# Turning the order of the weight chunks from group to group, and moving the first splits of the down projection into the last step of stage one

**Profile.** How to read it: one execution, slowest core, us unless ns; L and a number is a source line. 1 busy time by engine, 2 the same in 40 slices (tenths; PEclk the granted TensorE clock), 3 DMA queues, 4 the chain that set the end, 5 groups by cost and what they waited for, 6 DMA issues and landing times.

```text
span 1263.6 us, 23056 instructions
## 1 busy us (share of the span) xinstructions
PE 1208.8 (96%) x7104; PEld 1080.5 (86%) x7104; DVE 780.2 (62%) x1380; ACT 527.1 (42%) x1001; POOL 119.1 (9%) x207
## 2 busy tenths in 40 slices
PE   5899999899999999999999999978999999999997
PEld 4678888788888788888778888878999999999997
DVE  6766677766677776666776677545445454454543
ACT  4544444544444544444444444343333333343332
POOL 5222100001100000100000000010211112111110
PEclk8899999899999999999999999998999999999999
DMA  6598655766566568557556777375545455555530
GB/s 197 156 288 240 193 164 141 204 210 187 163 176 173 161 181 248 149 160 196 157 166 190 213 210 215 101 225 164 178 151 154 143 170 175 150 156 150 168 119 35
DMA packets 114493, 220.29 MB, mean 174 GB/s; under 512 B 26434, under 2 KB 68546, under 8 KB 114370
## 3 DMA queue, kind: packets, MB, share of 16 engines
q1 hardware_dynamic: 104960, 193.56, 52.8%
q0 software_dynamic: 8544, 23.60, 5.7%
q10 hardware_dynamic: 866, 1.66, 0.4%
HBM read 172.57 MB, written 46.14 MB: 173 GB/s over the span
## 4 chain that ended last, share of the span: by engine, by line
PE 86%; DVE 4%; ACT 3%; DMA 3%; issue 2%; SPq 2%; POOL 1%; POOLq 0%; ACTq 0%; DVEq 0%
PE ps L959 15%; PE ps L960 15%; PE ps L961 14%; PE ps L971 9%; PE ps L1105 6%; PE ps L1109 5%; PE ps L1113 4%; PE ps L1112 4%; PE ps L1107 4%; PE ps L1114 4%; PE ps L989 2%; ACT xo_hi L402 1%; DMA xst<-xg 1%; DVE xo_lo L659 1%; DVE w_lo L659 1%
## 5 line engine op out<-in xcount | busy, mean ns | idle before, releaser
L959 PE MATMUL ps<-xo_hi,w_hi 128*128 128x512 f32 x896 | 359.8, 402 | 24.0 <-DVE v L735 13.4
L960 PE MATMUL ps<-xo_lo,w_hi 128*128 128x512 f32 x896 | 354.8, 396 | 0.0
L961 PE MATMUL ps<-xo_hi,w_lo 128*128 128x512 f32 x896 | 352.1, 393 | 0.0
L959 PEld LDWEIGHTS ps<-xo_hi,w_hi 128*128 128x128 f32 x896 | 171.2, 191 | 55.7 <-DVE v L735 15.4
L961 PEld LDWEIGHTS ps<-xo_hi,w_lo 128*128 128x128 f32 x896 | 170.2, 190 | 38.0
L960 PEld LDWEIGHTS ps<-xo_lo,w_hi 128*128 128x128 f32 x896 | 171.5, 191 | 26.4
L971 PEld LDWEIGHTS ps<-t_st,bq 128*128 128x128 f32 x1024 | 158.8, 192 | 29.1 <-POOL bq L330 6.8
L659 DVE TENSOR_TENSOR hl<-h_raw,hh 128x1024 fp32r<-128x1024 f32 x64 | 78.4, 1225 | 158.8 <-ACT hh L402 158.8
L971 PE MATMUL ps<-t_st,bq 128*128 128x256 f32 x1024 | 165.3, 285 | 7.7 <-POOL bq L330 6.0
L1105 PE MATMUL ps<-wd_hl,hh 128*128 128x320 f32 x512 | 161.1, 315 | 7.8 <-DVE wd_hl L659 4.1
L659 DVE TENSOR_TENSOR w_lo<-wsum,w_hi 128x512 fp32r<-128x512 f32 x128 | 90.4, 707 | 122.4 <-ACT w_hi L402 122.3
(11 more groups left out here) (76 smaller groups left out, 1577.0 us busy)
## 6 DMA issues: line engine op xcount, KB each, us to landing
bq<-b_dram SPq DMA_DIRECT2D x992, 64.0 KB, 2.2
raw<-packed SPq DMA_DIRECT2D x64, 512.0 KB, 5.3
h_dram<-h_f SPq DMA_DIRECT2D x64, 512.0 KB, 3.7
h_raw<-h_dram SPq DMA_DIRECT2D x64, 512.0 KB, 4.1
ad_raw<-a_d SPq DMA_DIRECT2D x64, 128.0 KB, 2.8
xs<-x POOLq DMA_DIRECT2D x16, 512.0 KB, 5.2
y_out_dram<-ys POOLq DMA_DIRECT2D x30, 256.0 KB, 3.3
xst<-xg SPq DMA_DIRECT2D x14, 512.0 KB, 6.5
```

The lines of the kernel that those rows point to most:

```text
L959: pe.matmul(bank, st[0], mv[0], start=start and kk == 0, stop=False, skip_group_check=True)
L960: pe.matmul(bank, st[0], mv[1], start=False, stop=False, skip_group_check=True)
L961: m = pe.matmul(bank, st[1], mv[0], start=False, stop=kk == 1, skip_group_check=True)
```

**Old kernel.**

| quantity | value |
|---|---|
| median of 3 runs | 1261.6 us (1258.07 to 1262.27) |
| the profiled execution's own time | 1265.23 us |
| its span in the trace | 1263.6 us |
| TensorE (PE) busy | 1208.8 us, 96% |
| VectorE (DVE) busy | 780.2 us, 62% |
| ScalarE (ACT) busy | 527.1 us, 42% |
| mean granted TensorE clock | 0.983 |

**Computes.**

```python
def _lora_linear(x, W, A, B, adapter_indices):
    base = jnp.einsum('bsd,df->bsf', x, W)
    Ai, Bi = A[adapter_indices], B[adapter_indices]
    return base + jnp.einsum('bsr,brf->bsf', jnp.einsum('bsd,bdr->bsr', x, Ai), Bi)

gate = _lora_linear(x, Wg, Ag, Bg, idx)          # 512 -> 2048
up = _lora_linear(x, Wu, Au, Bu, idx)
h = jax.nn.silu(gate) * up
x = x + _lora_linear(h, Wd, Ad, Bd, idx)         # 2048 -> 512
x = x + jnp.einsum('bct,bcd->bdt', x, weights[idx])
```

**Modification.** Groups 0 and 2 walk the chunks from 0 to 15 as before; groups 1 and 3 walk the eight pairs of chunks backwards, and the two chunks of a pair forwards. So the first two steps of groups 1, 2 and 3 use the chunks that the last two steps of the group before used, in the same two buffers, and for these six steps no weights are loaded, summed or split; the numbers that semaphores are compared with follow (`load_no`). At a change of group six x operands are split in the last step, and one in the first step of the next group. In the last step of stage one ScalarE and VectorE also split the first batch of h and chunks 7 to 11 of the down weights, the first four loads of h are issued in the last two steps, and the last store of h goes behind the loads of the down weights. In the diff, waits for the weights that only take the new count are left out.

```diff
         def x_turn(g, k):
             return 7 * g + X_ORDER[g].index(XOPS[k])
 
+        def piece_of(g, k):
+            return PIECES - 1 - k if g % 2 else k
+        def chunk_of(s):
+            g, c = divmod(s, CH)
+            return piece_of(g, c // PIECE) * PIECE + c % PIECE
+        def fresh(s):
+            return s < STEPS and (s < CH or s % CH >= PIECE)
+        def load_no(s):
+            return s - PIECE * (s // CH)
         block = ctx.enter_context(nc.Block())
 
         @block.sync
         def _(sp):
             def load_w(s):
-                if s >= 2:
-                    sp.wait_ge(w_lo_done, 3 * (s - 2) + 1)
-                    sp.wait_ge(w_added, 4 * (s - 1))
-                sp.dma_start(raw[s % 2][:, :], packed[s % CH]).then_inc(w_in[s % 2], 16)
+                n = load_no(s)
+                if n >= 2:
+                    sp.wait_ge(w_lo_done, 3 * (n - 2) + 1)
+                    sp.wait_ge(w_added, 4 * (n - 1))
+                sp.dma_start(raw[s % 2][:, :], packed[chunk_of(s)]).then_inc(w_in[s % 2], 16)
 
             def load_x(g):
                 sp.wait_ge(x_lo_done, 7 * g)
...
                     sp.dma_start(xst[k][:, :], xg[g, :, k]).then_inc(x_in[k], 16)
 
             def store_h(s):
-                g, c = divmod(s, CH)
+                g, c = s // CH, chunk_of(s)
                 sp.wait_ge(h1_done, s + 1)
                 sp.wait_ge(h2_done, s + 1)
                 sp.dma_start(h_dram[4 * g:4 * g + 4, :, c, :].rearrange("q p t -> p q t"),
...
                     for half in range(2):
                         r = half * QR + (b % QS) * RANK
                         sp.dma_start(bq[n % 2][r:r + RANK, b // QS, :, :].bitcast(F32).rearrange("r k c -> r (k c)"),
-                                     b_dram[k, bass.ds(slot_numbers[b], 1)].rearrange("a r c -> (a r) c"))\
+                                     b_dram[piece_of(g, k), bass.ds(slot_numbers[b], 1)].rearrange("a r c -> (a r) c"))\
                             .then_inc(bq_in[n % 4], 16)
 
             def load_wd(c):
...
             load_w(2)
             gather_b(1, 0, SLOTS)
             for s in range(1, STEPS):
-                if s + 2 < STEPS:
+                if fresh(s + 2):
                     load_w(s + 2)
                 if s >= 2 and s // 2 + 1 < GROUPS * PIECES:
                     at = s % 2 * (SLOTS // 2)
...
                     load_wd(s - (STEPS - CH + 2))
                 if STEPS - CH + 8 <= s < STEPS - CH + 15:
                     load_wd(s - (STEPS - CH + 8) + 4)
-            load_h(0)
-            store_h(STEPS - 1)
-            load_h(1)
-            load_h(2)
+                if s >= STEPS - 2:
+                    load_h(2 * (s - (STEPS - 2)))
+                    load_h(2 * (s - (STEPS - 2)) + 1)
             for c in range(11, CH):
                 load_wd(c)
-            load_h(3)
+            store_h(STEPS - 1)
             for n in range(PAIRS * BATS):
                 p, q = divmod(n, BATS)
                 if q == 0:
...
                 hi(xo_hi[k][:, :], xst[src][:, :]).then_inc(x_hi_done, 1)
 
             def w_hi_raw(s):
-                act.wait_ge(w_in[s % 2], 16 * (s // 2 + 1))
+                act.wait_ge(w_in[s % 2], 16 * (load_no(s) // 2 + 1))
                 if s >= 2:
                     act.wait_ge(p4_done, s - 1)
                 hi(w_hi[s % 2][:, 0:3 * WB], raw[s % 2][:, 0:3 * WB]).then_inc(w_hi_done, 1)
 
             def w_hi_sum(s, half):
-                act.wait_ge(w_added, 4 * s + 3 + half)
+                act.wait_ge(w_added, 4 * load_no(s) + 3 + half)
                 a = half * 2 * WB
                 hi(w_hi[s % 2][:, 3 * WB + a:5 * WB + a], wsum[:, a:a + 2 * WB]).then_inc(w_hi_done, 1)
 
...
             def h_hi(n):
                 act.wait_ge(h_in[n % 4], 16 * (n // 4 + 1))
                 if n == 0:
-                    act.wait_ge(w_lo_done, 3 * STEPS)
+                    act.wait_ge(w_lo_done, 3 * (load_no(STEPS - 1) + 1))
                 if n == 1:
                     act.wait_ge(p4_done, STEPS - 1)
                 if n >= 3:
...
             silu_2(0)
             act.wait_ge(const_in, 48)
             hi(eye_r[:, :], eye_f[:, :])
-            for s in range(1, STEPS):
+            for s in range(1, STEPS - 1):
                 g, c = divmod(s, CH)
-                more = s + 1 < STEPS
                 first, last = c == 0 and g > 0, c == CH - 1 and g + 1 < GROUPS
+                more = fresh(s + 1)
+                if first:
+                    x_hi(g, 6)
                 if more:
                     w_hi_raw(s + 1)
                 keep_p1(s)
-                if first:
-                    x_hi(g, 4)
+                if last:
+                    x_hi(g + 1, 0)
                 keep_p5(s)
-                if first:
-                    x_hi(g, 5)
+                if last:
+                    x_hi(g + 1, 1)
                 if more:
                     w_hi_sum(s + 1, 0)
-                if last:
-                    x_hi(g + 1, 0)
                 keep_u2(s)
-                if first:
-                    x_hi(g, 6)
                 if more:
                     w_hi_sum(s + 1, 1)
                 if last:
-                    x_hi(g + 1, 1)
+                    x_hi(g + 1, 2)
+                    x_hi(g + 1, 3)
                 if 0 < s < PIECES:
                     b_hi(s)
                 if 5 <= c < 9 and g + 1 < GROUPS:
                     t_hi(g + 1, c - 5)
                 silu_1(s)
                 if last:
-                    x_hi(g + 1, 2)
-                    x_hi(g + 1, 3)
+                    x_hi(g + 1, 4)
+                    x_hi(g + 1, 5)
                 if STEPS - CH + 7 <= s < STEPS - CH + 14:
                     wd_hi(s - (STEPS - CH + 7))
                 silu_2(s)
+            s = STEPS - 1
+            keep_p1(s)
             h_hi(0)
+            keep_p5(s)
+            wd_hi(7)
+            keep_u2(s)
+            wd_hi(8)
             ad_hi(0, 0)
-            for c in range(7, CH):
+            wd_hi(9)
+            wd_hi(10)
+            silu_1(s)
+            wd_hi(11)
+            h_hi(1)
+            silu_2(s)
+            wd_hi(12)
+            ad_hi(0, 1)
+            for c in range(13, CH):
                 wd_hi(c)
-                if c == 8:
-                    ad_hi(0, 1)
-                    h_hi(1)
             ad_hi(0, 2)
             for n in range(PAIRS * BATS):
                 p, q = divmod(n, BATS)
...
             make_c11(0)
             make_c22(0)
             make_c12(0)
-            for s in range(1, STEPS):
+            for s in range(1, STEPS - 1):
                 g, c = divmod(s, CH)
-                more = s + 1 < STEPS
                 first, last = c == 0 and g > 0, c == CH - 1 and g + 1 < GROUPS
+                more = fresh(s + 1)
                 make_h2(s - 1)
                 make_h1(s - 1)
                 if first:
-                    x_lo(g, 4)
+                    x_lo(g, 5)
+                    x_lo(g, 6)
                 if more:
                     for k in range(4):
                         w_add(s + 1, k)
                     w_lo_raw(s + 1)
-                if first:
-                    x_lo(g, 5)
+                    w_lo_sum(s + 1, 0)
+                    w_lo_sum(s + 1, 1)
                 if last:
-                    x_lo(g + 1, 0)
-                if more:
-                    w_lo_sum(s + 1, 0)
-                if first:
-                    x_lo(g, 6)
-                if last:
-                    x_lo(g + 1, 1)
-                if more:
-                    w_lo_sum(s + 1, 1)
+                    for k in range(3):
+                        x_lo(g + 1, k)
                 if 5 <= c < 9 and g + 1 < GROUPS:
                     t_mask(g + 1, c - 5)
                 if 8 <= c < 15 and g + 1 < GROUPS and c != 11:
...
                 if 5 <= c < 9 and g + 1 < GROUPS:
                     t_lo(g + 1, c - 5)
                 if last:
-                    x_lo(g + 1, 2)
+                    x_lo(g + 1, 3)
                 make_u3(s)
                 make_c22(s)
                 if c == 14 and g + 1 < GROUPS:
...
                     wd_lo(s - (STEPS - CH + 7))
                 make_c12(s)
                 if last:
-                    x_lo(g + 1, 3)
-            make_h2(STEPS - 1)
-            make_h1(STEPS - 1)
+                    x_lo(g + 1, 4)
+            s = STEPS - 1
+            make_h2(s - 1)
+            make_h1(s - 1)
             h_lo(0)
+            wd_lo(7)
+            wd_lo(8)
+            make_c11(s)
             ad_lo(0, 0)
-            for c in range(7, CH):
+            wd_lo(9)
+            make_u3(s)
+            make_c22(s)
+            wd_lo(10)
+            make_c12(s)
+            wd_lo(11)
+            make_h2(s)
+            make_h1(s)
+            h_lo(1)
+            wd_lo(12)
+            ad_lo(0, 1)
+            for c in range(13, CH):
                 wd_lo(c)
-                if c == 8:
-                    ad_lo(0, 1)
```

(23 more changed lines are left out.)

**After the run.** Change in run time: -2.5%.

The changed kernel takes 1229.45 us (1229.04 to 1230.07, 4 runs) against 1261.93 us: 32.5 us less, a ratio of 0.9749 with a 95% interval of 0.9734 to 0.9765. The profiled execution's span is 1228.4 us against 1263.6 us before, 35.2 us less; the profiled execution of before took 1265.23 us itself, 3.3 us over its median.

What follows compares the result with a forecast made beforehand. The prediction took TensorE to set the time wherever it is fed, so only its starved stretches could be won: 1261.6 us less 18 at group boundaries and 11 at the change of stage, about 1233 us, between 1227 and 1243.

Steps and rivals of the forecast that it cites:

- TensorE is the bound, and only its gaps can be won: Whole kernel: TensorE sets the time wherever fed, busy 25.00 of 25.00 us from 885 us; only starved stretches can be won.
- The boundaries: Three boundaries between groups: about 20 us lost to idle time and lower clock; dropping weight work gains about 18 us.
- What stays at a boundary: An x split of 1.22 us ahead of the addition the last product awaits: about 0.6 us each time, clock not falling.
- The change of stage: Between 817 and 885 us: 15.3 us lost to idle time and clock; earlier splits and loads win 11 us.
- the margin at the adapters: At the change of stage: thin, as TensorE also arrives about 8 us earlier; so 11 us of the 15 counted.
- The sum: Whole kernel: 1261.6 us less 18 and 11 us gives about 1233 us, between 1227 and 1243.
- The way to the other side: Last step: in-order ScalarE waits for h or a late weight load, delaying TensorE's copies; about 1266 us, slower's chance 0.02.

Runs made afterwards that it cites:

- the first alone: Changed kernel with loads, splits and last store at the change of stage as before; turned walk and new x split order kept: 1241.8 us.
- the second alone: Kernel before plus only the early splits and loads and the later last store at the change of stage; walk and x splits as before: 1248.49 us.

**Why the prediction was right, and where its terms were off.**

**The main cause.** TensorE starved at the three changes of group because VectorE and ScalarE, in the order of their programs, still summed and split weights there beside the x operands, and it starved at the change of stage because the first splits of the down projection began only when stage one was over, with the gathers of adapters behind them. The change takes the weight work out of the boundaries and orders the x splits anew (19.0 us: 1248.49 us without these two against 1229.45 us for the whole change), and it puts the first splits of stage two into the last step and their loads ahead of it (12.4 us: 1241.8 us without this part).

**TensorE is the bound, and only its gaps can be won: right.** With the change it is busy for 43.00 of 43.00 us across the change of stage and 25.82 of 26.00 us at each boundary, and the kernel is shorter by nearly what the windows had shown as lost: they account for 33.9 of the 35.2 us between the two spans (the medians differ by 32.5 us).

**The boundaries, forecast at 18 us: 19.0 us measured, right in size, with one cause left out.** The forecast took it that the weight work is the cause. With all weights summed and split again, and nothing else undone, a gap of 3.07 us came back at each boundary and the kernel took 1243.83 us; with only the six loads put back it took 1229.88 us. So it is the engines' work and not the transfers. The forecast put no price on the order of the x splits, and it matters by itself: with the old order the third x split still waits behind a Silu, a gap of 1.9 us stays, and the kernel takes 1236.23 us. With the rest of the change in place the turned walk alone gives 12.3 us and the new order alone 4.7 us; together they give 2 us more than the sum. So the walk alone, which the forecast priced at 18 us, would have fallen short of it, and the number came out because the change also moved the x splits. VectorE's timeline shows why a place in the order can cost so much: `v` never passes the x subtraction ahead of it, though before the change TensorE stood idle for 3.13 us with its earlier products done. The Trainium skill, "Perfetto Trace Analysis", section on the TensorE instruction, says that ScalarE, VectorE and GpSimd work strictly first in, first out; the trace agrees, with `v` 3.47 us behind `p_s` for an x split of 1.23 us and the 1.64 us of waiting for it.

**What stays at a boundary, forecast at 0.6 us each: too much.** It is 0.18 us. The 1.22 us subtraction does stand ahead of the addition, as forecast, but it starts right behind `p_s` with no wait, so nearly all of it fits into the time that TensorE still works on the product before. The clock stayed full, 1.00 in all three windows, but a gap of 0.6 us was not there to try the forecast on.

**The change of stage, forecast at 11 us of 15: the term was sized too small, 12.4 us measured.** The gathers were to begin about 3 us after the end of stage one (near 823 us in the times of before, where it ended near 820 us) and began 3.8 us after it, where they had come about 14 us after it before. But the margin at the adapters, called thin, held better than counted: 1.0 us of idle time is left and the clock stays full, where the forecast left 4 us. (By the windows of the two profiled executions the change of stage won 14.3 us; the one of before was 3.3 us over its median, and 12.4 us is the difference of medians.) In the changed kernel the chain that ended last runs through the gathers on SP to the landing of the adapters at 833.55 us, 32.1 us earlier than before; measured from the end of stage one in each kernel that is 33.9 us instead of 45.5.

```profile
831.54 2.01 DMA ad_raw<-a_d
```

The loads alone were not enough: with early loads but the splits behind the last step the kernel took 1237.36 us, 4.4 us better than with neither early and 7.9 us worse than with both; early splits without early loads were not run. In the changed kernel SP, which issues these loads and the gathers, waited 7.7 us in total, five times and at most 2.1 us, for the splits of down chunks, and before the change 8.3 us, of which 7.0 us in one wait; the gathers behind began only afterwards. The Trainium skill, "DMA: Bandwidth & Descriptors", section on the anatomy of one DMA (the GpSimd path), says that the DMA engines do not wait on semaphores and that any such wait happens on the issuing sequencer; the trace agrees for SP, with these 7.7 us.

**The sum.** 1233 us was forecast and 1229.45 us measured, within 1227 to 1243. Both terms were about a microsecond short (18 for 19.0, 11 for 12.4); the microsecond that is left of the 3.6 lies within the spread of the runs of before (1258.07 to 1263.48 us).

**The way to the other side, that ScalarE waits for a load inside the last step and holds TensorE up: half of it came.** ScalarE does wait for a late weight load there: 2.41 us for chunk 11 of the down weights.

```profile
795.70 0.62 ACT L481 ACTIVATE p_s<-p_s 128x512 f32<-128x512 f32 x1
798.74 0.72 ACT L417 ACTIVATE wd_hl<-wd_raw 128x256 fp32r<-128x256 f32 x2 [2.41 <-DMA wd_raw<-wd]
```

It does so behind the first Silu, when every copy of the step that TensorE waits for is made, and TensorE stays busy for 43.00 of 43.00 us. But the wait is not free of consequence, as the chain that ended last goes through it (lines of that chain, start us, us, what; `h_f` is the h of the step, and SPq L205 issues its store):

```profile
793.25 5.46 DMA wd_raw<-wd
...
801.63 0.69 DVE h_f L785
802.34 0.38 SPq L205
```

ScalarE's second Silu, at 800.32 us, stands behind this load and a split of h, though its input was ready at 799.3 us; so the last h, its store and the gathers behind the store come up to 1.0 us later. That is an estimate from these rows, about the size of the idle time that is left at the adapters (1.03 us); no run tried it. The first h batch, loaded two steps ahead, was there in time (its split follows the first copy at once).

**What to carry to other kernels.**

Where an engine in program order feeds a saturated TensorE, look for the one instruction that the matmul waits for, and count what stands ahead of it in that step; work that recurs at a boundary can be dropped by walking back and forth where, as here, the last operands are still split in their buffers. When work moves under a saturated stretch, move the loads that it needs as well, and see what stands behind them in the same queue of issues: here the early loads, with the last store moved behind the down weights, gave 4.4 us and the early splits 7.9 us more, as the gathers behind them began 3.8 instead of 10.4 us after stage one. The two parts, which act on separate gaps, added up (the first alone 19.2 us, the second alone 12.5 us, both 32.5 us), so here a list of gaps with their clock beside them was most of the forecast.

**What the runs showed of the hardware.**

The clock does not answer to a gap in the same way each time. The first boundary had the same two gaps, 3.13 and 1.35 us, in the kernel before and in the one with only the change of stage mended (which had 0.2 us more); over the window from 222 to 248 us the granted clock was 0.87 in the one and 1.00 in the other. With the turned walk but the x splits in their old places one gap of 1.9 us stood at each boundary, with 24.08 of 26.00 us busy, and the clock (the mean of the levels 2.4 and 1.2 GHz over the stretch) was full at the first and third and lower at the second:

```profile
222.00:248.00 26.00, 24.08 (x121) 20.27 (x120) 19.04 (x25) 13.51 (x20) 0.00 (x0) 1.00 0.74 201
421.00:447.00 26.00, 24.08 (x113) 20.20 (x112) 18.19 (x26) 11.87 (x18) 0.00 (x0) 0.93 0.69 195
```

So the clock's share of a boundary's price, 0 to 3.4 us here, is known only within these bounds.

Issuing small gathers is slow: twelve of 32 KB take 7.85 to 8.89 us on SP in the stretches shown, about 0.7 us each, while one lands 1.8 us after its issue (median). Not all of this is the DMA's own issue, which takes 0.32 to 0.37 us in most rows of the chain; the rest goes mostly to reading the number of each sequence's adapter, once for three gathers (0.27 us for its load alone). The Trainium skill, "DMA: Bandwidth & Descriptors", section on issuing engines, calls the time that a sequencer takes to initiate a DMA usually small beside the DMA itself; here the issue alone is about a fifth of the 1.8 us, and twelve such gathers stand ahead of the next pair's adapters.
